# The last norm of the image transformer inside its attention loop; the joint attention's rows loaded in groups and stored image by image

### What is the reference?

```python
def _L0_tok_ref(x, ...):
    ...
    h = jnp.concatenate([cls, tok], axis=1) + pos_embed
    for i in range(DEPTH):                       # 4
        y = layernorm(h, ln1_w[i], ln1_b[i])
        ...                                      # attention, 8 heads of 16
        h = h + (o @ proj_w[i] + proj_b[i])
        y = layernorm(h, ln2_w[i], ln2_b[i])
        y = jax.nn.gelu(y @ fc1_w[i] + fc1_b[i], approximate=False)
        h = h + (y @ fc2_w[i] + fc2_b[i])
    return layernorm(h, norm_w, norm_b)

h = _L0_tok_ref(x, ...)
h = jnp.concatenate([h, _L0_txt_ref(x_txt, ...)], axis=1)
h = h + _L0_attn_ref(_layernorm(h, axis=-1), L0_attn_w_qkv, L0_attn_w_agg, L0_attn_b_agg)
h = h + _L0_ffn_ref(...)                         # mixture of experts
...
```

### Which lines change?

The last norm is no longer a phase. In the rounds of the last layer three events are added for each image: `statsD` (VectorE, mean and variance), `zD` (ScalarE normalises into a tile `NR`; GpSimd then multiplies by the norm's weight and adds its bias) and `storeD` (the sync engine stores the image's rows to `hA`). The reciprocal root of the variance is taken in the `rsqrt` events that the loop has already, over up to 24 columns instead of 16, and two more of these events follow at the end. The joint attention issues its own loads, in groups of four images and 24 transfers ahead of its weights, and the statistics of an image wait for its group alone; a new event `store` writes an image when its residual addition is done. `final_norm_phase` and `move_phase` are gone. In the diff the bodies of the removed functions are left out.

```diff
--- before.py
+++ after.py
@@ -68,7 +68,9 @@
     return linked, count
 
 
-def attention_phase(nc, tag, H, tokens, group, layers, w, ident, identb, mask_in):
+def attention_phase(nc, tag, H, tokens, group, layers, w, ident, identb, mask_in, source=None, result=None, norm=None):
     geo = Geometry(tokens)
@@ -130,7 +132,13 @@
                     put(c + 19 + g, "y2T", k, g, 0)
                     put(r + FIRST_ST + J + PER + g, "fc1", k, g, 0)
                     put(r + FIRST_ST + J + PER + 5 + 2 * g, "fc2", k, g, 0)
-        for k in range(N + 3):
+                    if k >= N - rounds:
+                        put(r + 3 * PER + 7 + 2 * g, "statsD", k, g, 0)
+                        put(r + 3 * PER + 17 + 4 * g, "zD", k, g, 0)
+                        put(r + 3 * PER + 20 + 4 * g, "storeD", k, g, 0)
+                else:
+                    put(end + 10, "store", k, g, 0)
+        for k in range(N + 5):
             put((k - 1) * PER + 14, "rsqrt", k, 0, 0)
         order = []
         for t in sorted(tick):
@@ -196,13 +204,15 @@
             Z2 = sb("Z2", [P, G, nt, P])
             y2T = sb("y2T", [P, G, T])
             hid = sb("hid", [P, G, 2, T])
-
-        st6 = sb("st6", [P, 2 * nt, 6])
-        mv = sb("mv", [P, 2 * G * nt, 2])
-        var = sb("var", [P, 2 * G * nt])
-        rs = sb("rs", [P, 2 * G * nt])
-        nm = sb("nm", [P, 2 * G * nt])
-        tmp = sb("tmp", [P, 2 * G * nt])
+            Wn = sb("Wn", [P, 2, P])
+            NR = sb("NR", [P, G, nt, P])
+
+        st6 = sb("st6", [P, 3 * nt, 6])
+        mv = sb("mv", [P, 3 * G * nt, 2])
+        var = sb("var", [P, 3 * G * nt])
+        rs = sb("rs", [P, 3 * G * nt])
+        nm = sb("nm", [P, 3 * G * nt])
+        tmp = sb("tmp", [P, 3 * G * nt])
         banks = [ctx.enter_context(nc.psum_tensor(f"{tag}_ps{i}", [P, 512], F32)) for i in range(8)]
         SB, GB = banks[0:4], banks[8 - NGB:8]
         OB = [banks[4][:, 0:T], banks[4][:, 2 * P:2 * P + T]] if wide else [banks[4][:, 0:T], banks[5][:, 0:T]]
@@ -240,6 +250,11 @@
         weights_in = [signal(f"weights_in{x}") for x in range(LW)]
         ready = signal("ready")
         prepared = signal("prepared")
+        x_in = [signal(f"x_in{x}") for x in range(BATCH // 4 if source is not None else 0)]
+        n_ready = signal("n_ready")
+        n_scaled = signal("n_scaled")
+        n_done = signal("n_done")
+        stored = [signal(f"stored{g}") for g in range(G)]
 
         def weight_loads(l):
             to = l % LW
@@ -279,6 +294,14 @@
             @block.sync
             def _(e):
                 e.dma_start(mask[:, :], mask_in).then_inc(ready, 16)
+                if norm is not None:
+                    e.dma_start(Wn[:, :, :], norm.rearrange("(o a) b -> o (a b)", o=1).to_broadcast([P, 2 * P]))\
+                        .then_inc(ready, 16)
+                for x in range(len(x_in)):
+                    for t in range(nt):
+                        e.dma_start(H[:, 4 * x:4 * x + 4, t, :],
+                                    source[4 * x:4 * x + 4, geo.start[t]:geo.start[t] + P, :]
+                                    .rearrange("b p c -> p b c")).then_inc(x_in[x], 16)
                 for l in range(LW):
                     for dst, src in weight_loads(l):
                         e.dma_start(dst, src).then_inc(weights_in[l], 16)
@@ -291,6 +314,18 @@
                         e.wait_ge(weights_in[(l + 1) % LW], 16 * NW * ((l + 1) // LW))
                         for dst, src in weight_loads(l + 1):
                             e.dma_start(dst, src).then_inc(weights_in[(l + 1) % LW], 16)
+                    if ev in ("store", "storeD"):
+                        if ev == "store":
+                            b, n = use["proj", k, g, 0]
+                            e.wait_ge(gfree[b], n + 1)
+                            rows = image(k, g)
+                        else:
+                            e.wait_ge(n_done, u - (N - rounds) * G + 1)
+                            rows = NR[:, g, :, :]
+                        for t in range(nt):
+                            o = geo.own[t]
+                            e.dma_start(result[k % rounds * G + g, geo.start[t] + o:geo.start[t] + P, :],
+                                        rows[o:P, t, :]).then_inc(stored[g], 16)
                     if ev == "split":
                         e.wait_ge(parts_ready, 2 * (u + 1))
                         if k > 0:
@@ -313,6 +348,8 @@
                         for p in range(3):
                             e.dma_start(QS[96 + p:97 + p, k % 2, g, :, :], MT[p * HEADS:(p + 1) * HEADS, g, :])\
                                 .then_inc(m_stacked[g], 16)
+                for g in range(G):
+                    e.wait_ge(stored[g], 16 * nt * rounds)
 
             @block.tensor
             def _(e):
@@ -461,6 +498,15 @@
                         at = g * nt + j
                         e.activation(Z[:, g, j, :], image(k, g)[:, j, :], ACT.Identity, scale=rs[:, at:at + 1],
                                      bias=nm[:, at:at + 1]).then_inc(z_ready, 1)
+                    if ev == "zD":
+                        e.wait_ge(rs_ready, k + 5)
+                        if k > N - rounds:
+                            e.wait_ge(stored[g], 16 * nt * (k - N + rounds))
+                        for t in range(nt):
+                            at = (2 * G + g) * nt + t
+                            a = e.activation(NR[:, g, t, :], image(k, g)[:, t, :], ACT.Identity, scale=rs[:, at:at + 1],
+                                             bias=nm[:, at:at + 1])
+                        a.then_inc(n_ready, 1)
                     if ev == "yT":
                         weights_of(e, k, g)
                         turned(k, g, ev, yT[:, g, :], 2, 3, yT_ready)
@@ -541,6 +587,15 @@
                         for x in range(2):
                             e.tensor_tensor(parts[:, g, x, 2 - 2 * x, :], rest[:, g, x, :], parts[:, g, x, 1, :],
                                             ALU.subtract).then_inc(parts_ready, 1)
+                    if ev == "zD":
+                        done = u - (N - rounds) * G + 1
+                        e.wait_ge(ready, 32)
+                        e.wait_ge(n_ready, done)
+                        e.tensor_tensor(NR[:, g, :, :], NR[:, g, :, :], Wn[:, 0:1, :].to_broadcast([P, nt, P]),
+                                        ALU.mult).then_inc(n_scaled, 1)
+                        e.wait_ge(n_scaled, done)
+                        e.tensor_tensor(NR[:, g, :, :], NR[:, g, :, :], Wn[:, 1:2, :].to_broadcast([P, nt, P]),
+                                        ALU.add).then_inc(n_done, 1)
                     if ev == "split":
                         e.tensor_tensor(image(k, g), image(k, g), rowp[:, lw:lw + 1, :].to_broadcast([P, nt, P]),
                                         ALU.add).then_inc(h_biased, 1)
@@ -566,7 +621,7 @@
                 e.memset(KS[96:128, :, :, :, :], -1.0)
                 linked(e.memset(VA[:, :, :, :, :, :], 0.0))
                 linked(e.memset(table[:, :], 0.0))
-                e.wait_ge(ready, 16)
+                e.wait_ge(ready, 32 if norm is not None else 16)
                 for b in range(2):
                     for t in range(nt):
                         ins = e.tensor_copy(VA[:, b, :, t, :, HD],
@@ -576,11 +631,22 @@
                     lw, q, u = k // rounds % LW, k % 2, k * G + g
                     if ev == "statsC":
                         statistics(image(k, g), C + g * nt, 1)
+                    if ev == "statsD":
+                        b, n = use["fc2", k, g, 0]
+                        e.wait_ge(gfree[b], n + 1)
+                        statistics(image(k, g), (2 * G + g) * nt, 2)
                     if ev == "statsA":
+                        if x_in:
+                            e.wait_ge(x_in[(k * G + g) // 4], 16 * nt)
                         statistics(image(k, g), A + g * nt, 0)
                     if ev == "rsqrt":
                         n0 = A if 0 <= k < N else C
                         n1 = 2 * G * nt if mlp and 0 <= k - 3 < N else G * nt
+                        if mlp and k - 4 >= N - rounds:
+                            n1 = 3 * G * nt
+                            n0 = 2 * G * nt if k - 3 >= N else n0
+                            if k - 4 > N - rounds:
+                                e.wait_ge(n_ready, (k - 4 - N + rounds) * G)
                         if n0 < n1:
                             if k > 0:
                                 e.wait_ge(z_ready, min(k, N) * G * nt)
@@ -2076,98 +2142,6 @@
         sems.finish()
 
 
-def final_norm_phase(nc, H, hA, wb, group=4):
...
-def move_phase(nc, tag, H, geo, rows, store):
...
 IMAGE, TEXT = 197, 77
 TOKENS = IMAGE + TEXT
 
@@ -2196,15 +2170,15 @@
                                         x=d["x"]), ident)
             attention_phase(nc, "vit", H, IMAGE, 4, 4,
                             dict(qkv=d["vit_qkv"], proj=d["vit_proj"], cols=d["vit_cols"], rows=d["vit_rows"],
```

(10 more changed lines are left out.)

### What did one profiled run look like?

One profiled execution on the slowest core, in us unless ns is written; L12 is line 12 of the kernel. 1 busy time (PEld: TensorE's weight loads), 2 busy tenths in 40 slices (PEclk: granted clock), 3 DMA queues, 4 the chain that ended last, 5 costly groups with the idle time before them and its releaser, 6 DMA issues. The chain is left out here.

```text
span 5211.0 us, 98262 instructions
## 1 busy us (share of the span) xinstructions
PE 4009.8 (77%) x31045; PEld 2928.0 (56%) x31045; DVE 3553.8 (68%) x11340; ACT 2044.0 (39%) x4899; POOL 2362.2 (45%) x2960
## 2 busy tenths in 40 slices
PE   8588888888888606888847797869999999973660
PEld 8466666666666503444434796546666666652550
DVE  3777777777777656777746434768888888875332
ACT  1366666666666504556535464311111111100220
POOL 2333333333333212222217566626666666657547
PEclk9799999999999857889978898979999999985785
DMA  6222232222222122222251222220000000021332
GB/s 205 80 77 74 72 85 71 78 76 77 79 72 77 34 74 60 63 67 60 64 172 52 68 71 63 74 68 5 4 5 4 5 4 5 4 61 56 104 106 77
DMA packets 378455, 332.93 MB, mean 64 GB/s; under 512 B 149377, under 2 KB 326993, under 8 KB 375393
## 3 DMA queue, kind: packets, MB, share of 16 engines
q1 hardware_dynamic: 355489, 284.65, 19.7%
q0 software_dynamic: 20224, 41.00, 2.7%
q10 hardware_dynamic: 2240, 1.05, 0.1%
HBM read 208.37 MB, written 116.52 MB: 62 GB/s over the span
## 5 line engine op out<-in xcount | busy, mean ns | idle before, releaser
L1742 PE MATMUL dil_ps<-dil_AT,dil_spread 128*128 128x274 f32 (+9 forms) x2496 | 706.6, 395 | 45.8 <-DVE dil_AV L1905 42.5
L615 DVE TENSOR_REDUCE vit_Mx<-vit_ps 128x2 f32<-128x394 f32 x1024 | 553.4, 564 | 133.4 <-PE vit_ps L358 95.6
L1804 POOL TENSOR_TENSOR dil_AV<-dil_AV 128x548 f32<-128x548 f32 (+8 forms) x288 | 402.4, 1397 | 464.3 <-DVE dil_AV L1905 459.8
L490 ACT ACTIVATE vit_PR<-vit_ps 128x394 f32<-128x394 f32 x1024 | 493.3, 497 | 297.3 <-PE vit_ps L371 245.0
L533 POOL CAST vit_parts<-vit_qk 128x197 bf16<-128x197 f32 x256 | 83.0, 355 | 1075.8 <-ACTq L482 1046.6
L1742 PEld LDWEIGHTS dil_ps<-dil_AT,dil_spread 128*128 128x128 f32 x2496 | 427.3, 191 | 251.5 <-issue 132.0
L1905 DVE TENSOR_TENSOR dil_AV<-dil_ps,dil_vpad 128x274 f32<-128x274 f32 (+9 forms) x1248 | 473.9, 410 | 120.0 <-PE dil_ps L1742 104.7
L1873 DVE TENSOR_TENSOR dil_PR<-dil_q,dil_kpad 128x1096 f32<-128x1096 f32 (+5 forms) x416 | 460.8, 1127 | 3.5 <-ACT dil_kpad L1771 3.1
L358 PE MATMUL vit_ps<-vit_KS,vit_QS 96*128 96x197 bf16 x2048 | 360.3, 260 | 102.2 <-DVE vit_Mx L615 72.7
L615 DVE TENSOR_REDUCE att_Mx<-att_ps 128x1 f32<-128x274 f32 x768 | 317.5, 439 | 141.6 <-PE att_ps L358 122.6
L941 POOL DMA_INDIRECT moe_zs<-moe_Z,moe_slot x276 | 266.0, 964 | 242.5 <-DVE moe_slot L1303 159.3
(11 more groups left out here) (325 smaller groups left out, 9361.9 us busy)
## 6 DMA issues: line engine op xcount, KB each, us to landing
vit_scr<-vit_parts SPq DMA_DIRECT2D x128, 295.5 KB, 3.8
emb_XI<-in_x SPq DMA_DIRECT2D x16, 1182.0 KB, 8.8
vit_QS<-vit_scr SPq DMA_DIRECT2D x128, 147.8 KB, 2.6
vit_KS<-vit_scr SPq DMA_DIRECT2D x128, 147.8 KB, 2.7
att_scr<-att_parts SPq DMA_DIRECT2D x32, 411.0 KB, 3.9
vit_QS<-vit_scr SPq DMA_DIRECT2D x128, 98.5 KB, 2.5
vit_KS<-vit_scr SPq DMA_DIRECT2D x128, 98.5 KB, 2.5
moe_xs<-moe_zs SPq DMA_DIRECT2D x152, 64.0 KB, 1.8
```

Of the source, the lines that this page charges most:

```text
L490: e.activation(PR[:, i % SLOTS, :], SB[b][:, 0:JW], ACT.Exp, scale=HD ** -0.5)\
L615: e.tensor_reduce(Mx[:, g, ts[0]:ts[-1] + 1, h], SB[b][:, 0:JW].rearrange("p (t k) -> p t k", k=T), AX.X, ALU.max).then_inc(sfree[b], 1)
L1742: e.matmul(BB[j % BBS][:, c:T], spread[:, FOUR * gr + slot, :], AT[:, g % 2, s, c:T], start=True, stop=True).then_inc(b_ready, 1)
L1804: e.tensor_tensor(pairs[:, :, 0, c:T], pairs[:, :, 0, c:T], pairs[:, :, 1, c:T], ALU.add)\
```

### How long did it take before?

| | |
|---|---|
| time, median of 3 runs | 5225.93 us (5224.16 to 5227.99) |
| the profiled execution | 5212.87 us, span 5211.0 us |
| TensorE (PE) busy | 4009.8 us, 77% |
| VectorE (DVE) busy | 3553.8 us, 68% |
| GpSimd (POOL) busy | 2362.2 us, 45% |
| ScalarE (ACT) busy | 2044.0 us, 39% |

### Did it help?

Faster: a run takes 2.3% less time than it did.

| | before | after |
|---|---|---|
| time, median | 5225.05 us (5217.70 to 5227.99) | 5106.20 us (5095.12 to 5110.10) |
| ratio, 95% interval | | 0.9771 (0.9753 to 0.979) |
| the profiled execution | 5212.87 us, span 5211.0 us | 5095.12 us, span 5093.3 us |

A forecast was written before the change was run, and what follows sets the result against it. Between and behind the attentions barriers let nothing overlap, so TensorE stands still and every microsecond there is the kernel's. 106 + 19 + 15 - 8 - 3 - 3 = 126 us off 5226 gave 5100 us, between 5084 and 5117.

The forecast's parts named there:

- Most of the norm's stretch goes away, about 106 us: Between last image addition and joint load's issue: 121.2 us shrink to an estimated 15, so the load starts some 106 earlier.
- The first joint projection moves 19 us towards the load's issue, held there by the weights: Load's first issue to first joint projection: 46.2 us become 27, weights queueing behind all 24 transfers; gain 19.
- The store behind the joint attention shrinks to 6 us, a gain of 15: Last joint addition to next phase's first issue: 20.8 us become 6, only last image's store and barrier remaining; gain 15.
- The stores inside the joint attention cost 3 us: Joint attention: stores ahead of the row copies on the sync engine's queue give back 3 us.
- The feared case: Joint attention: 32 stores each delay row copies and TensorE some 4.4 us, 140 in all; about 5240 us; slower 0.01.
- The norm's work in the last layer's rounds mostly fits into gaps, 11 us in all: Late image attention: added statistics and normalisations mostly fit gaps; 8 us given back in rounds, 3 in the drain.
- the drain: End of the image attention: added norm work was allowed to cost 3 us there.
- the 8 us: Image attention's five full rounds: allowed cost of the added statistics and normalisations on VectorE and ScalarE.

### Why the sum held, and which term was mis-sized

The kernel became 119 us faster, 5106.2 us where 5100 was forecast, because the last norm left the path: it had 121.2 us to itself between the image attention's last addition and the load of the joint rows, with TensorE idle, and now 14.2 us stay there. With the norm in the rounds and the joint loads and stores left as phases, the kernel took 5138.4 us instead of 5226.2, which is 88 of the 119 us.

- **Most of the norm's stretch goes away, about 106 us.** Right: 107.0. It goes by overlap and not by the loss of the loop's barriers alone: the norm left as a phase but unrolled, without loop and barriers, still took 86.3 us from the last addition to the load, and the kernel gained 31 us.
- **The first joint projection moves 19 us towards the load's issue, held there by the weights.** Right in size (18.7) and in cause: TensorE's first wait ended with the last weight transfer, `att_Wp`, 25.9 us after the first row load was issued, and with the weights issued first the first projection came 20.8 instead of 28.0 us after the phase's first issue. So the rows did not set the start; the place of the weights behind them did. Most of that wait passed before the weights were issued at all: the sync engine was busy for 19.6 us with issuing the 24 row loads, and `att_Wp` was issued 22.6 us after the first of them and landed 3.3 us later. The Trainium skill's page "DMA: Bandwidth & Descriptors" says in its section "Queues, rings and completion order" that each DMA engine takes the descriptors of a ring in their order; the trace agrees as far as it goes: a row load landed 5.4 us after its issue (median), so the last ones were still under way when the weights were issued, and the last weight landed behind them. How much of the wait is this order and how much the late issue is not told apart here.
- **The store behind the joint attention shrinks to 6 us, a gain of 15.** Slightly under-sized: 3.5 us remain in place of 20.8, a gain of 17.3.
- **The stores inside the joint attention cost 3 us.** None shows: from the first projection to the last addition 687.4 us passed, 688.6 before. The feared case, in which each store holds up the copies of rows behind it on the sync engine, did not occur.
- **The norm's work in the last layer's rounds mostly fits into gaps, 11 us in all.** This is the step that failed. The rounds lost 20.7 us, where 8 were allowed, and the drain 1.1, where 3 were allowed. Part of it is a wrong count: the 8 us were for five full rounds, but the stretch holds the statistics of seven, 28 images with four VectorE instructions each (862 instructions instead of 750). The rest is that next to nothing fitted into gaps: a round cost 3.0 us and not 1.6.

  VectorE's statistics are the cause. Without them the seven rounds took 307.8 us, against 326.3 with them and 305.6 before the change; without ScalarE's normalisations they took 323.8. VectorE's busy time there rose by 26 us, from 218.5 to 244.5. Of that, 20.5 us are the new statistics, about as much as the stretch grew; most of the rest are older instructions that took longer, such as the normalisations of the layers, 412 ns each before and 475 after.

  VectorE was idle for 86.5 of its 305 us before, and still for 80.5 after. Of the idle time before, 62 us were waits for results of TensorE (the projection 17.9, the transposed maxima 16.7, the scores 15.1, the second feed-forward product 12.8), and the new statistics stand in VectorE's order ahead of work for which TensorE waits in its turn. With ScalarE's normalisations left out, TensorE's waits for VectorE in this stretch add up to 48 us, against 29 before the change, at the same granted clock of 0.92; that is about the loss. In the changed kernel itself the clock in the stretch was 0.89, and TensorE was busy 5 us longer with the same matmuls; whether the statistics lowered the clock is not shown.

A piece of the timeline shows the order, first before, then after:

```profile
1599.73 0.56 DVE L615 TENSOR_REDUCE vit_Mx<-vit_ps 128x2 f32<-128x394 f32 x1
...
1600.20 0.47 DVE L560 BATCH_NORM_STATS2 vit_st<-H 128x6 f32<-128x128 f32 x2
1600.71 0.25 DVE L563 BATCH_NORM_AGGREGATE vit_mv<-vit_st 128x2 f32<-128x6 f32 x2
1600.99 0.42 DVE L669 TENSOR_TENSOR H<-vit_ps,H 128x256 f32<-128x256 f32 x1
1601.34 1.03 DVE L615 TENSOR_REDUCE vit_Mx<-vit_ps 128x2 f32<-128x394 f32 x2
...
1601.57 2.05 PE L439 MATMUL vit_ps<-vit_W,vit_hid 128*128 128x128 f32 x8 [0.61 <-DVE H L669]
```

```profile
1615.84 0.56 DVE L681 TENSOR_REDUCE vit_Mx<-vit_ps 128x2 f32<-128x394 f32 x1
...
1616.32 0.47 DVE L615 BATCH_NORM_STATS2 vit_st<-H 128x6 f32<-128x128 f32 x2
1616.83 0.25 DVE L618 BATCH_NORM_AGGREGATE vit_mv<-vit_st 128x2 f32<-128x6 f32 x2
1617.11 0.49 DVE L615 BATCH_NORM_STATS2 vit_st<-H 128x6 f32<-128x128 f32 x2
1617.63 0.25 DVE L618 BATCH_NORM_AGGREGATE vit_mv<-vit_st 128x2 f32<-128x6 f32 x2
1617.91 0.42 DVE L735 TENSOR_TENSOR H<-vit_ps,H 128x256 f32<-128x256 f32 x1
1618.25 1.04 DVE L681 TENSOR_REDUCE vit_Mx<-vit_ps 128x2 f32<-128x394 f32 x2
...
1618.48 2.05 PE L476 MATMUL vit_ps<-vit_W,vit_hid 128*128 128x128 f32 x8 [1.28 <-DVE H L735]
```

From the start of one row maximum to that of the next, 1.61 us became 2.41, and the 0.80 us is the added pair of statistics. It stands ahead of the residual addition, and TensorE's wait for that addition grew from 0.61 to 1.28 us. Where in the order the statistics would be free was not tried.

That the total came so near is partly luck. By the traces 117.7 us were gained where 126 were forecast: the rounds cost 12.7 us more than allowed, the other terms of the forecast came out 9.1 us better between them, and the stretches that the change does not touch lost 4.8 on balance.

What stays open: the loads and stores of the joint attention, changed alone, gave 49 us by the medians, while the stretches that they touch account for 35. The two halves, each changed alone, add up to 137 us by the medians and to 116 by the spans of the profiled executions, and the whole change gave 119 and 117.7. The unchanged rounds alone scatter by up to 24 us between traces, as told below, so neither sum settles whether the halves simply add.

### What carries over to other kernels?

Here a phase behind a barrier cost its whole length, and removing the loop and the barriers inside it bought only part of that (35 of 121 us); moving its work under a loop in which TensorE is busy most of the time took away 107 us and gave back 22 in the loop. What is given back is to be read from the order of work on the engine that feeds the busiest one, and not from its idle share: here 20.5 us of new VectorE work, in a stretch where VectorE idled 28% of the time, cost 20.7. And a load that is split so that work can start early lets it start early only if the small transfers that the work also needs are issued ahead of it: here the first projection came 7 us earlier with the weights in front.

### What did the runs show of the hardware?

The first 24 intervals between the image attention's table loads hold the same instructions in the same order in every kernel of this study, and still took 1201.3 us before, 1208.3 with the change, and 1224.8 in the kernel without the statistics. The mean granted clock goes with it, in the same window of each of the three traces (the counts differ because a slower kernel does less of its work in a window of fixed length, and because some matmul records can be missing):

```profile
292.00:1490.00 1198.00, 1019.73 (x9573) 768.07 (x9573) 916.04 (x3161) 791.02 (x1795) 445.33 (x859) 0.93 0.29 76
```

```profile
292.00:1490.00 1198.00, 1021.72 (x9527) 769.79 (x9529) 913.15 (x3152) 785.48 (x1782) 445.66 (x863) 0.92 0.28 76
```

```profile
292.00:1490.00 1198.00, 1025.84 (x9372) 771.91 (x9371) 897.51 (x3106) 772.75 (x1751) 435.95 (x842) 0.90 0.28 74
```

A mean of 0.90 to 0.93 is mostly the level of 2.4 GHz with some time at 1.2; TensorE was busy for 85% of the window in all three. The kernel with the norm as an unrolled phase, whose image attention is that of before to the line, took 1218.2 us there at 0.91, so the norm's move is not needed to lower it. Why executions differ in it was not settled. It makes up 7 of the 9 us that the changed kernel's profile lost ahead of the first new instruction; the other 2 lie ahead of the first table load.

Some of VectorE's small operations took almost four times as long while GpSimd made its passes over the norm's rows. Of the same code on 8 columns, the first two rows ran with GpSimd idle and the others under its passes:

```profile
1832.10 0.17 DVE L52 TENSOR_SCALAR vit_rs<-vit_var 128x8 int32<-128x8 int32 x1
1832.30 0.17 DVE L54 TENSOR_TENSOR vit_tmp<-vit_rs 128x8 f32<-128x8 f32 x1
...
1837.73 0.63 DVE L52 TENSOR_SCALAR vit_rs<-vit_var 128x8 int32<-128x8 int32 x1
1838.29 0.72 POOL L594 TENSOR_TENSOR vit_NR<-vit_NR,vit_Wn 128x256 f32<-128x256 f32 x1
1838.39 0.64 DVE L54 TENSOR_TENSOR vit_tmp<-vit_rs 128x8 f32<-128x8 f32 x1
```

The Trainium skill's page "SBUF — State Buffer" says in its section "SBUF: two separate sides" that GpSimd and certain VectorE instructions, those with two SBUF inputs among them, share a pair of ports, which whichever starts first holds for its whole instruction while the other is blocked. The trace agrees: the operation at 1838.39, with two inputs in SBUF, took 0.64 us in place of 0.17 and ended at 1839.03, 0.02 us behind the GpSimd pass that had begun ahead of it. At this place it cost nothing, as nothing reads that last root.
